# Feed-forward preparation per tile inside the rounds of local attention

## The diff under test

The token shift for the feed-forward part becomes three transfers per tile within the core's memory (into `hs`, eight tiles of room), issued in the round in which the tile of `xa` is added. VectorE takes the statistics of one tile per round, one round later. GpSimd works out the inverse deviation and the negated scaled mean per block, and ScalarE normalises in place, in rounds 12 to 20. TensorE turns the tiles singly or in pairs in rounds 13 to 20, into columns of a bank that the output projection leaves free, and VectorE copies them with gain and bias. The last four tiles are normalised and turned behind the rounds. The first block's three hidden products stand in rounds 19 and 20. GpSimd writes the residual with its bias into `xs`, no longer into a buffer of its own, and the matrices of the shift products and their load are gone.

```diff
+    def normed_in(i):
+
+        return {12: (0,), 13: (1,), 14: (2,), 15: (3,), 16: (4, 5), 17: (6, 7), 19: (8, 9), 20: (10, 11)}.get(i, ())
+
+    def turned_in(i):
+
+        return {13: (0,), 14: (1,), 15: (2,), 16: (3,), 17: (4, 5), 18: (6, 7), 20: (8, 9)}.get(i, ())
...
-    stat = ctx.enter_context(nc.sbuf_tensor(f"stat_{layer}", [P, TPB, 2, 6], F32))
-    hn = early[:, 2, 2 * BLK:3 * BLK].rearrange("p (t c) -> p t c", t=TPB)
-    hnT = early[:, 0:2, 3 * BLK:4 * BLK]
-    res = early[:, 2:4, 3 * BLK:4 * BLK].rearrange("p b (t c) -> p b t c", t=TPB)
+    x, rstd, mv, shifted_mean = keep["x"], keep["rstd"], keep["mv"], w["shifted_mean"]
+    stat = ctx.enter_context(nc.sbuf_tensor(f"stat_{layer}", [P, 2, 6], F32))
+    hs = early[:, 2:4, 2 * BLK:3 * BLK].rearrange("p n (t c) -> p n t c", c=D)
+    hnT = early[:, :, 3 * BLK:4 * BLK]
     gate = early[:, 2:4, 0:BLK]
     hid = early[:, 0:2, 0:3 * BLK].rearrange("p b (c s) -> p b c s", c=3)
-    SH, HB, HID_BANKS, YB = VB, PA, (SC, QK), OB
+    HS, HB, HID_BANKS, YB = 2 * TPB, YO, ((SC, SC + 1), (VB, PA)), OB
...
+    LAG_H = LAG_O + 1
     ROUNDS = T + LAG_O + 1
+    FIRST_FFN = T + LAG_P - 1
...
+            def shift_tokens(t):
+                if t >= 2:
+                    sp.wait_ge(s_hs[t % 2], 48 * (t // 2))
+                if t >= HS:
+                    sp.wait_ge(s_ht, t - HS + 1)
+                else:
+                    sp.wait_ge(s_t, 2 * min(T, t + LAG_T))
+                sp.wait_ge(s_xa, t + 1)
+                half = slice(D // 2, D)
+                before = xa[P - 1:P, t - 1, half] if t else kT[0:1, 0, 0:WIN]
+                sp.dma_start(tile_of(t)[:, 0:D // 2], xa[:, t, 0:D // 2]).then_inc(s_hs[t % 2], 16)
+                sp.dma_start(tile_of(t)[1:P, half], xa[0:P - 1, t, half]).then_inc(s_hs[t % 2], 16)
+                sp.dma_start(tile_of(t)[0:1, half], before).then_inc(s_hs[t % 2], 16)
+
+            for i in range(ROUNDS):
+                if 0 <= i - LAG_T < T:
+                    shift_values(i - LAG_T)
+                if 0 <= i - LAG_O < T:
+                    shift_tokens(i - LAG_O)
+                if i == T and not last:
+                    sp.wait_ge(s_plain, T)
+                    sp.wait_ge(s_turned, 2 * T)
+                    for n in range(2):
+                        sp.dma_start(w["tab"][:, n, :, :, :], a["xpos"][n]).then_inc(s_tab, 16)
...
+                    if turned_in(t - 1):
+                        pe.wait_ge(s_htc, turned_in(t - 1)[-1] + 1)
...
-            def shift_tokens(b):
-
-                pe.wait_ge(s_xa, TPB * (b + 1))
-                if b >= 1:
-                    pe.wait_ge(s_hn, 2 * TPB * b)
-                else:
-                    pe.wait_ge(s_tc, 2 * T)
-                    pe.wait_ge(s_vc, T)
-                for j in range(TPB):
-                    t = TPB * b + j
-                    dst = ps[:, SH, j * D // 2:(j + 1) * D // 2]
-                    mm = pe.matmul(dst, shift[:, 0, :], xa[:, t, D // 2:D], start=True, stop=t == 0)
-                    if t >= 1:
-                        mm = pe.matmul(dst, shift[:, 1, :], xa[:, t - 1, D // 2:D], start=False, stop=True)
-                mm.then_inc(s_sh, 1)
-
-            def turn_normed(b):
-                pe.wait_ge(s_hn, 2 * TPB * (b + 1))
-                if b >= 1:
-                    pe.wait_ge(s_htc, b)
-                else:
-                    pe.wait_ge(s_pac, U)
-                for j in range(TPB):
-                    mm = pe.transpose(ps[:, HB, j * P:(j + 1) * P], hn[:, j, :], ident[:, :])
-                mm.then_inc(s_ht, 1)
+            def turn_normed(tiles):
+                pe.wait_ge(s_hn, tiles[-1] + 1)
+                if tiles[0] >= 1:
+                    pe.wait_ge(s_htc, tiles[0])
+                first = 0 if len(tiles) == TPB else P
+                for n, t in enumerate(tiles):
+                    at = first + n * P
+                    pe.transpose(ps[:, HB, at:at + P], tile_of(t), ident[:, :]).then_inc(s_ht, 1)
...
+                if i == FIRST_FFN:
+                    hidden(0, 0)
...
+                if i == FIRST_FFN + 1:
+                    hidden(0, 2)
...
+                if turned_in(i):
+                    turn_normed(turned_in(i))
                 if 0 <= i - LAG_O < T:
                     project_out(i - LAG_O)
-                if i == T + 2:
-                    shift_tokens(0)
-                if i == T + 3:
-                    turn_normed(0)
-                    shift_tokens(1)
-                if i == T + 4:
-                    hidden(0, 0)
-            for b in range(NB + 1):
-                if 0 < b < NB:
+                if i == FIRST_FFN:
+                    hidden(0, 1)
+            turn_normed((10, 11))
+            for b in range(1, NB + 1):
+                if b < NB:
                     hidden(b, 0)
-                if b >= 1:
-                    project_down(b - 1)
+                project_down(b - 1)
                 if b < NB:
                     hidden(b, 1)
-                if b + 1 < NB:
-                    turn_normed(b + 1)
-                if b + 2 < NB:
-                    shift_tokens(b + 2)
+                if b == 2:
+                    turn_normed((12, 13, 14, 15))
                 if b < NB:
                     hidden(b, 2)
...
+            def normalise_shifted(t):
+                act.wait_ge(s_rs, t // TPB + 1)
+                act.activation(tile_of(t), tile_of(t), ACT.Identity, bias=shifted_mean[:, t:t + 1],
+                               scale=rstd[:, t:t + 1]).then_inc(s_hn, 1)
...
-                if i == T + 3:
-                    copy_normed(0)
+                for t in normed_in(i):
+                    normalise_shifted(t)
                 if 0 <= i - LAG_S < T:
                     exp(2 * (i - LAG_S) + 1)
-            for b in range(NB):
+                if i == FIRST_FFN:
+                    gelu(0, 0)
+                    gelu(0, 1)
+            gelu(0, 2)
+            for b in range(1, NB):
                 gelu(b, 0)
                 gelu(b, 1)
-                if b + 1 < NB:
-                    copy_normed(b + 1)
+                if b == 1:
+                    for t in range(3 * TPB, T):
+                        normalise_shifted(t)
                 gelu(b, 2)
...
+            def deviation_shifted(b):
+                tiles = slice(TPB * b, TPB * (b + 1))
+                pool.wait_ge(s_mv, TPB * (b + 1))
+                pool.tensor_scalar(mv[:, tiles, 1], mv[:, tiles, 1], 1e-5, None, ALU.add).then_inc(s_eps, 1)
+                pool.wait_ge(s_eps, 3 * b + 1)
+                pool.tensor_tensor(rstd[:, tiles], mv[:, tiles, 1], half[:, 0:TPB], ALU.pow).then_inc(s_eps, 1)
+                pool.wait_ge(s_eps, 3 * b + 2)
+                pool.tensor_tensor(shifted_mean[:, tiles], mv[:, tiles, 0], rstd[:, tiles], ALU.mult).then_inc(s_eps, 1)
+                pool.wait_ge(s_eps, 3 * b + 3)
+                pool.tensor_scalar(shifted_mean[:, tiles], shifted_mean[:, tiles], -1.0, None, ALU.mult).then_inc(s_rs, 1)
...
+                if t in (LAG_H + TPB - 1, LAG_H + 2 * TPB - 1):
+                    deviation_shifted(t // TPB - 2)
+            deviation_shifted(2)
+            deviation_shifted(3)
...
-            def shift_stats(b):
-                n = 2 * TPB * b
-                for j in range(TPB):
-                    dve.bn_stats(stat[:, j, 0, :], xa[:, TPB * b + j, 0:D // 2]).then_inc(s_st, 1)
-                dve.wait_ge(s_sh, b + 1)
-                for j in range(TPB):
-                    dve.bn_stats(stat[:, j, 1, :], ps[:, SH, j * D // 2:(j + 1) * D // 2]).then_inc(s_st, 1)
-                for j in range(TPB):
-                    dve.wait_ge(s_st, n + TPB + j + 1)
-                    dve.bn_aggr(mv[:, TPB * b + j, :], stat[:, j, :, :].rearrange("p a b -> p (a b)")).then_inc(s_mv, 1)
-
-            def normalise_shifted(b):
-                dve.wait_ge(s_rs, b + 1)
-                if b >= 1:
-                    dve.wait_ge(s_ht, b)
-                for j in range(TPB):
-                    t = TPB * b + j
-                    dve.tensor_scalar(hn[:, j, 0:D // 2], xa[:, t, 0:D // 2], mv[:, t, 0:1], rstd[:, t:t + 1],
-                                      ALU.subtract, ALU.mult).then_inc(s_hn, 1)
-                    dve.tensor_scalar(hn[:, j, D // 2:D], ps[:, SH, j * D // 2:(j + 1) * D // 2], mv[:, t, 0:1],
-                                      rstd[:, t:t + 1], ALU.subtract, ALU.mult).then_inc(s_hn, 1)
+            def shifted_stats(t):
+                dve.wait_ge(s_hs[t % 2], 48 * (t // 2 + 1))
+                if t >= 2:
+                    dve.wait_ge(s_mv, t - 1)
+                dve.bn_stats(stat[:, t % 2, :], tile_of(t)).then_inc(s_st, 1)
+                dve.wait_ge(s_st, t + 1)
+                dve.bn_aggr(mv[:, t, :], stat[:, t % 2, :]).then_inc(s_mv, 1)
+
+            def copy_normed(tiles):
+                dve.wait_ge(s_ht, tiles[-1] + 1)
+                first = 0 if len(tiles) == TPB else P
```

(24 more changed lines are left out.)

## The computation

```python
x = x + attention(layernorm(x))
y = layernorm(x)
for l in range(2):
    h = shift_token(y)                      # second half of the columns comes from the token before
    q, k, v = split(h @ wqkv[l])            # 8 heads of 64
    ...                                     # l2norm, rotary, window of 64 and the window before
    y = y + o @ wo[l]
    h = shift_token(y)
    h = (h - mean(h)) / sqrt(var(h) + 1e-5) * lg[l] + lb[l]
    a, g = split(h @ w1[l] + b1[l])         # 341 each
    y = y + (a * gelu(g)) @ w2[l] + b2[l]
return x + y
```

## The kernel as it stood

| | us |
|---|---|
| median of three runs (922.05 to 923.83) | 923.7 |
| the profiled execution's own time | 924.34 |
| its span in the trace | 922.5 |
| TensorE busy in the span | 826.4 |
| VectorE busy | 662.3 |
| ScalarE busy | 579.7 |
| GpSimd busy | 325.3 |

### Its profile

One profiled execution on the slowest core, in us unless ns is written; L12 is line 12 of the kernel. 1 busy time (PEld: TensorE's weight loads), 2 busy tenths in 40 slices (PEclk: granted clock), 3 DMA queues, 4 the chain that ended last, 5 costly groups with the idle time before them and its releaser, 6 DMA issues. The chain is left out here.

```text
span 922.5 us, 20148 instructions
## 1 busy us (share of the span) xinstructions
PE 826.4 (90%) x7836; PEld 448.9 (49%) x7836; DVE 662.3 (72%) x1356; ACT 579.7 (63%) x1261; POOL 325.3 (35%) x271
## 2 busy tenths in 40 slices
PE   5768899999899999999986799999797699999897
PEld 2324433333323323344365467667664366677655
DVE  5768889899989999998026657775462577776553
ACT  3663475788488898888953677766222386766422
POOL 4420000000000000000017998985421998887231
PEclk9985888899889999999999999999799799999999
DMA  5000000000000000000033111112100011111001
GB/s 185 1 1 2 1 2 2 1 2 2 1 2 1 2 1 2 2 2 2 2 117 141 32 29 36 26 36 68 55 1 0 12 37 36 25 36 36 8 12 35
DMA packets 16946, 22.99 MB, mean 25 GB/s; under 512 B 2730, under 2 KB 10324, under 8 KB 16596
## 3 DMA queue, kind: packets, MB, share of 16 engines
q1 hardware_dynamic: 16852, 21.70, 8.3%
HBM read 12.26 MB, written 1.05 MB: 14 GB/s over the span
## 5 line engine op out<-in xcount | busy, mean ns | idle before, releaser
L678 DVE TENSOR_REDUCE max_part<-ps 128x1 f32<-128x512 f32 (+3 forms) x640 | 342.9, 603 | 24.7 <-PE ps L555 12.0
L634 ACT ACTIVATE probs<-ps 128x512 f32<-128x512 f32 (+3 forms) x640 | 289.5, 548 | 64.5 <-PE ps L571 36.2
L555 PE MATMUL ps<-k_stack,q_stack 48*128 48x512 bf16 (+3 forms) x640 | 166.4, 376 | 5.4 <-ACT probs L634 2.0
L571 PE MATMUL ps<-q_stack,k_stack 50*128 50x512 bf16 (+3 forms) x640 | 165.2, 366 | 6.3 <-DMA q_stack<-max_rows 3.8
L586 PE MATMUL ps<-probs,v_rows 128*32 128x512 f32 (+3 forms) x1280 | 154.1, 554 | 2.6 <-ACT early L640 1.6
L661 POOL CAST max_high<-max_neg 128x16 bf16<-128x16 f32 x16 | 3.2, 198 | 366.6 <-DVE max_neg L685 366.6
L1391 POOL TENSOR_TENSOR norms_l<-norms_l,minus_half 128x16 f32<-128x16 f32 x32 | 93.8, 2931 | 2.7
L1459 DVE TENSOR_TENSOR early<-ps,xpos_tab 128x1024 f32<-128x1024 f32 x32 | 39.2, 1225 | 75.4 <-ACT early L1273 70.5
L555 PEld LDWEIGHTS ps<-k_stack,q_stack 48*128 48x128 bf16 x640 | 48.9, 98 | 91.0 <-DVE max_part L678 43.7
L571 PEld LDWEIGHTS ps<-q_stack,k_stack 50*128 50x128 bf16 x640 | 47.7, 95 | 89.5 <-DVE max_part L678 38.2
L1383 POOL TENSOR_TENSOR early<-early 128x1024 f32<-128x1024 f32 x32 | 75.6, 2363 | 23.7 <-DVE early L1446 23.7
(11 more groups left out here) (122 smaller groups left out, 1368.0 us busy)
## 6 DMA issues: line engine op xcount, KB each, us to landing
v_shifted<-v_l SPq DMA_DIRECT2D x62, 130.0 KB, 2.3
early<-in_rope SPq DMA_DIRECT2D x4, 512.0 KB, 8.3
xpos_tab<-in_xpos SPq DMA_DIRECT2D x2, 1024.0 KB, 6.8
wqkv<-in_wqkv SPq DMA_DIRECT2D x2, 768.0 KB, 7.5
xpos_tab<-in_xpos SPq DMA_DIRECT2D x2, 768.0 KB, 9.6
x_rows<-in_x SPq DMA_DIRECT2D x4, 256.0 KB, 4.2
q_stack<-max_rows SPq DMA_DIRECT2D x64, 2.0 KB
out<-x_rows SPq DMA_DIRECT2D x4, 256.0 KB, 2.3
```

Source lines behind the costliest of these rows:

```text
L555: mm = pe.matmul(dst, qs[own(par), pair, t // TPB, t % TPB * P:(t % TPB + 1) * P], ks[own(par), pair, c, 0:keys], start=True, stop=not diag)
L571: mm = pe.matmul(dst, ks[own_with_max(par), pair, kt // TPB, kt % TPB * P:(kt % TPB + 1) * P], qs[own_with_max(par), pair, q, off:BLK], st ...
L634: act.activation(probs[:, s % DEPTH, j // 2, par, 0:BLK - off], ps[:, plan.slot_bank[plan.score_slot[s][j]], 0:BLK - off], ACT.Exp, scale= ...
L678: dve.tensor_reduce(mpart[:, t % 2, 2 * par + pair % 2, c:c + 1], ps[:, plan.unit_bank[n], 0:width(n)], X_AXIS, ALU.max).then_inc(s_smr, 1)
```

## A guess before measuring

The prediction took TensorE to bound the rounds. Each layer was to gain 16 to 17 us, less the costs given back, net 13 us, 26 in all: 898 us, between 888 and 910.

## On the chip

The edit saved 2.6% of the run time.

The changed kernel takes 899.07 us (median of four runs, 897.44 to 899.86) against 922.88 us for the kernel before (four runs, 919.93 to 923.83). The ratio is 0.9741, with a 95% interval of 0.972 to 0.9762. The profiled executions have spans of 897.2 and 922.5 us.

What follows compares the result with a forecast made beforehand.

Steps and rivals of the forecast that it cites:

- TensorE bounds the rounds: In the rounds, TensorE was taken as the limit: busy 9.66 of 10 us, at full clock.
- the removed shift products: Four blocks of shift products leave TensorE in each layer: about 8 us, 1.7 each at full clock, 3.2 for the slow one.
- The waits before turnings and first products: At each layer's end, TensorE's idle time of about 5.5 us should close, as the normalised tiles are ready early.
- the low clock behind them: At each layer's end, the cost of TensorE's fallen clock, about 3 us, should go with the idle time.
- The last second product: At the first layer's end, walking the new order put its end near 690.5 us in place of 707.4: 16 to 17 us per layer.
- Two projections per layer wait: In each layer, two projections wait for a copy that VectorE makes after its sums: 0.9 us each given back.
- turning adds about 1 us to full rounds: In full rounds of each layer, turning the tiles on TensorE gives back about 1 us.
- VectorE's extra 0.5 us per round: In the rounds, VectorE's added work fits the 1.8 us per round that it waits for ScalarE's squares.
- A late residual: In each layer, it was counted with two loads as giving back another 1 us or so together.
- the constants' reload and the table load: Ahead of the last shifts and ahead of Gelu, per layer; with a late residual they give back another 1 us or so.
- the second layer gains as the first: Both layers were forecast the same net gain: 13 us per layer, 26 in all.
- The first block's hidden products: Moved into rounds where TensorE waits, they were to fall into that idle time; no size of their own was given.

Runs made afterwards that it cites:

- the first comparison: Changed kernel with GpSimd's residual additions of the first three blocks put ahead of the fourth block's deviation, against the changed kernel: 898.97 us against 899.07.

## Afterwards

### Why the prediction was right, and where a step missed

The forecast was 898 us with a range of 888 to 910; 899.07 was measured. That it came so near is in part luck: the spans of the two traces differ by 25.3 us, and 3.2 of them lie in stretches that hold nothing of the change, which leaves some 22 us where 26 were forecast. The main cause of the gain of 23.8 us (922.88 to 899.07) is the end of each layer, in two parts of like size. The token shift left TensorE: the kernel before without its 31 shift products per layer, all else in place, took 910.2 us in place of 922.0. And the statistics, the normalising, most turnings and the first hidden products came ahead of the end: the changed kernel with as many spare products added took 906.7 us. Alone the parts save 11.8 us (95% interval 8.3 to 15.1) and 15.3 us (11.7 to 18.8); together they save a little less than the sum, since products of that size partly fall into waits that the changed kernel still has: of 14.8 us of spare products only 8.5 lengthened the layers' ends. Which of its moves carries the second part was not run apart, but for the first hidden products, at 1.2 us.

- *TensorE bounds the rounds, and the removed shift products are worth about 8 us per layer.* Right in kind: without them the layers' ends shortened by 7.7 and 6.7 us.
- *The waits before turnings and first products, about 5.5 us, and the low clock behind them, about 3 us, go.* Right in the first layer: between round 15 and the last addition it takes 67.8 us in place of 83.9, at a clock of 1.00 behind the rounds, and of the waits 0.93 and 0.74 us remain. The last second product was to end near 690.5 us before the costs of the new order, near 694 with them; it ended at 690.12 us (687.18 + 2.94). Some 3 us of that are chance: that trace was 1.3 us early on entering the layer and 1.6 us faster in rounds 0 to 5, which hold nothing of the change.
- *Two projections per layer wait 0.9 us each for a copy that VectorE makes after its sums, and turning adds about 1 us to full rounds.* Right in kind, and a little too dear: rounds 13 to 15 take 1.9 us longer in both layers, with the turnings of these rounds in them. TensorE's timeline of the changed kernel shows the projection of round 15 behind the copy (L1540); the engine idles 0.62 us there, and as long in the round before:

```profile
620.21 1.10 PE L1082 MATMUL ps<-wqkv,h_t 128*128 128x512 f32 x2 [0.62 <-DVE early L1540]
```

- *VectorE's extra 0.5 us per round fits its idle time.* Right: rounds 5 to 13 take 70.75 us against 70.88, and 70.50 in both kernels in the second layer.
- *A late residual, with the constants' reload and the table load, costs 1 us or so, and the second layer gains as the first: 13 us each.* This step failed. The second layer's end gained 10.7 us where the first gained 16.1; less the 1.9 us of rounds 13 to 15, that is 8.8 and 14.2 us. In the last layer GpSimd adds both the bias and the input to the residual, 1.27 us each, and both come after the last block's deviation. VectorE waited 4.08 us for them and TensorE 2.12 us for VectorE's next product; the clock was 0.83 in the stretch that followed. With three of the four residuals ahead of that deviation, the ends took 67.27 us in both layers: 0.5 us less in the first and 3.5 in the second, of which 1.9 remained in a second trace of the changed kernel, where the clock did not fall behind the same wait. In the first pair of traces the late residual thus makes 3.0 (3.5 less 0.5) of the 5.4 us between the two gains; the other 2.4 lay in the kernel before, whose second layer had a shorter end to lose (81.4 us against 83.9). On one chip the kernel with the early residuals took 896.6 to 898.2 us against 901.0. The reload and the table load were not run apart.
- *The first block's hidden products fall into rounds where TensorE waits.* The prediction gave this no price of its own, and it was worth little. Put back behind the rounds, they cost 1.2 us in all (900.28 us), no more than the spread of the runs: 2.2 us in the first layer's end, while the second's was 0.8 us shorter, as the changed kernel lost time there to the late residual.

VectorE works its queue in order, and that turned a late residual into a wait of TensorE: in the trace of the changed kernel the addition that waits 4.08 us starts at 869.39 us, and the product of the halves, which doesn't need the residual, at 870.00. The Trainium skill says so of VectorE, ScalarE and GpSimd ("PSUM — Partial Sum Buffer", section "Engine vs sequencer instructions": their queues are strict FIFO); the trace agrees.

### What to carry to other kernels

Work that only prepares the next stage belongs in the idle time of the engines beside the bound one, tile by tile, and a shift between partitions can leave the bound engine for the DMA queues if a round lies between its issue and its use. When such work moves forward, look for what then comes last: here a residual that VectorE had not waited for in the kernel before became its longest wait in the second layer's end (4.08 us), and as VectorE works in order, a product that TensorE needed waited behind it. And read a stage's gain from that stage, in more than one trace of each kernel: a low clock elsewhere hid one change's 4.0 us in the first comparison of whole times, and a second trace put the same gain at 2.4.

### What the runs showed of the hardware

The granted clock of the same rounds of the same kernel differs between executions. Rounds 0 to 5 of the second layer took 35.93 and 38.02 us in two traces of the changed kernel, and rounds 0 to 5 of the first took 40.7 us in two traces and 41.75 to 42.35 in five others, always with the same work on TensorE. In one stretch of 5 us, from 505 to 510 us, the granted clock was 1.00 in one trace of the changed kernel and 0.66 in the other (a mean of the two levels, 2.4 and 1.2 GHz). Nor does the same wait always bring the low clock: in the second layer's end TensorE idled 2.12 us before the same product in both traces, and the four passes that followed took 3.01 us in one and 1.95 in the other. The Trainium skill ("TensorE: Matmul & The Clock Gate", section "What's actually happening") states of a kernel's start that how many matmuls run at the low clock varies from run to run; these traces agree, and show the like in the middle of a kernel. For two kernels some 3 us apart, whole times of a few runs were not enough: the first comparison gave 0.1 us, the second about 3.

A tile that is shifted by a partition through transfers is not at once there: for the last tile of the first layer VectorE began the statistics 4.5 us after the start of the addition that released the transfers (659.01 to 663.51 us), 2.25 us of it idle.

```profile
663.51 0.29 DVE L1532 BATCH_NORM_STATS2 stat<-early 128x6 f32<-128x128 f32 x1 [2.25 <-DMA early<-xa]
```
